# The end of a retention pipeline: order of a bias add, a split scaling, and a softmax in two parts

## What was changed

- Every group: the add of `sb2` on POOL is issued behind the sum with the gate of the next group (`add_sb2`) and no longer between the row scaling and that sum.
- The last group: of its four tiles two are scaled on POOL and two on DVE (`second_norm_half`).
- The softmax is taken in two parts, tiles 0 to 23 and tiles 24 to 31 (`PARTS`). The maximum and the subtraction of the first part stand on DVE ahead of the residual of the last group, its exponential on ACT behind the last SiLU, its sum, reciprocal and products on DVE behind the last row scaling.
- The probabilities are multiplied straight into the search layout `prob_j`, and by a second product into `rows`; before, `prob_j` was copied from `rows`.
- Waits are counted anew: PE turns `prob_j` after the third of four products, the DMA of the table waits for all four.

```diff
--- before.py
+++ after.py
@@ -73,6 +73,7 @@
 PT = 128 // ET
 PK = PT * (ET - 1) + SA
 MID = T // 2
+PARTS = ((0, TG * (NG - 2)), (TG * (NG - 2), NP))
 
 
 def chunk_rows(c):
@@ -319,8 +320,8 @@
                         load_xn(i, p)
 
                 sp.wait_ge(h_copied, NP)
-                sp.wait_ge(hn_ready, NG)
-                sp.wait_ge(pr_ready, 1)
+                sp.wait_ge(hn_ready, NG + 1)
+                sp.wait_ge(pr_ready, 4)
                 sp.dma_start(prob_rows.rearrange("(i p) c -> p i c", p=T2), rows[:, :, :]).then_inc(table_out, 16)
 
                 def load_expert(e, p):
@@ -395,11 +396,14 @@
 
                     pool.wait_ge(rstd_ready, g + 4)
                     r = rstd[(g + 1) % 2][:, LN2]
-                    for u in range(TG):
+                    for u in range(TG if g < NG - 1 else TG // 2):
                         ins = nc.gpsimd.tensor_scalar(rows[:, TG * g + u, 0:D], h_all[:, TG * g + u, :], r[:, u:u + 1], nmr[(g + 1) % 2][:, 1, u:u + 1],
                                                       ALU.mult, ALU.add)
                     ins.then_inc(hn_ready, 1)
-                    pool.wait_ge(hn_ready, g + 1)
+
+                def add_sb2(g):
+
+                    pool.wait_ge(hn_ready, g + 1 if g < NG - 1 else NG + 1)
                     hg = h_all[:, TG * g:TG * g + TG, :]
                     nc.gpsimd.tensor_tensor(hg, hg, sb2[:].unsqueeze(1).to_broadcast([T2, TG, D]), ALU.add).then_inc(sb2_added, 1)
 
@@ -409,6 +413,8 @@
                         second_norm(i - 2)
                     if i <= NG:
                         sum_gate(i - 1)
+                    if i >= 2:
+                        add_sb2(i - 2)
 
                 def add_residual(g, p):
                     pool.wait_ge(shy_taken, g + 1)
@@ -588,6 +594,11 @@
                     act.wait_ge(lg_ready, g + 1)
                     nc.scalar.copy(logit[:, TG * g:TG * g + TG, :], bank[2][0:T2, 0:TG * E].rearrange("p (u e) -> p u e", u=TG)).then_inc(lg_done, 1)
 
+                def exp_logits(r):
+                    act.wait_ge(lx_ready, r + 1)
+                    lo, hi = PARTS[r]
+                    nc.scalar.activation(logit[:, lo:hi, :], logit[:, lo:hi, :], ACT.Exp).then_inc(le_ready, 1)
+
                 act.wait_ge(h_copied, NP)
                 act.wait_ge(wts2_in, WTS2)
                 act.wait_ge(zeroed, 3)
@@ -600,6 +611,8 @@
                         copy_lt(i + 1)
                     if back:
                         silu(i - 1)
+                    if i == NG:
+                        exp_logits(0)
                     if ahead:
                         split_q(i + 1)
                         copy_k(i + 1)
@@ -613,8 +626,7 @@
                     if last:
                         take_logits(i - 2)
 
-                act.wait_ge(lx_ready, 1)
-                nc.scalar.activation(logit[:], logit[:], ACT.Exp).then_inc(le_ready, 1)
+                exp_logits(1)
 
                 def gelu_shared(g, p, first=False):
                     for c in range(HC):
@@ -906,6 +918,47 @@
                     nc.vector.tensor_tensor(hg, bank[0][0:T2, :].rearrange("p (u c) -> p u c", u=TG), hg, ALU.add).then_inc(h2_done, 1)
                     dve.wait_ge(h2_done, g + 1)
 
+                n_steps = 0
+                m = [n_steps]
+
+                def then(ins):
+
+                    m[0] += 1
+                    ins.then_inc(step, 1)
+                    dve.wait_ge(step, m[0])
+
+                def less_max(r):
+
+                    lo, hi = PARTS[r]
+                    dve.wait_ge(lg_done, hi // TG)
+                    then(nc.vector.tensor_reduce(lmax[:, lo:hi], logit[:, lo:hi, :], AX.X, ALU.max))
+                    nc.vector.tensor_tensor(logit[:, lo:hi, :], logit[:, lo:hi, :], lmax[:, lo:hi].unsqueeze(2).to_broadcast([T2, hi - lo, E]),
+                                            ALU.subtract).then_inc(lx_ready, 1)
+
+                def probabilities(r):
+
+                    lo, hi = PARTS[r]
+                    n = hi - lo
+                    dve.wait_ge(le_ready, r + 1)
+                    then(nc.vector.tensor_reduce(lsum[:, lo:hi], logit[:, lo:hi, :], AX.X, ALU.add))
+                    then(nc.vector.reciprocal(lsum[:, lo:hi], lsum[:, lo:hi]))
+                    nc.vector.tensor_tensor(prob_j[:].rearrange("p j (c e) -> p c j e", e=E)[:, lo // TG:hi // TG],
+                                            logit[:, lo:hi, :].rearrange("p (c j) e -> p c j e", j=TG),
+                                            lsum[:, lo:hi].rearrange("p (c j) -> p c j", j=TG).unsqueeze(3).to_broadcast([T2, n // TG, TG, E]),
+                                            ALU.mult).then_inc(pr_ready, 1)
+                    nc.vector.tensor_tensor(rows[:, lo:hi, D:ROW], logit[:, lo:hi, :], lsum[:, lo:hi].unsqueeze(2).to_broadcast([T2, n, E]),
+                                            ALU.mult).then_inc(pr_ready, 1)
+
+                def second_norm_half():
+
+                    g = NG - 1
+                    dve.wait_ge(rstd_ready, NG + 3)
+                    r = rstd[NG % 2][:, LN2]
+                    for u in range(TG // 2, TG):
+                        ins = nc.vector.tensor_scalar(rows[:, TG * g + u, 0:D], h_all[:, TG * g + u, :], r[:, u:u + 1], nmr[NG % 2][:, 1, u:u + 1],
+                                                      ALU.mult, ALU.add)
+                    ins.then_inc(hn_ready, 1)
+
                 for i in range(0, NG + 1):
                     if i < NG:
                         for k in range(4):
@@ -914,30 +967,16 @@
                         group_norm(i - 1)
                     if i + 2 < NG:
                         moments(i + 2, mean_var1)
+                    if i == NG:
+                        less_max(0)
                     if i >= 1:
                         residual(i - 1)
                         moments(i - 1, mean_var2)
                     root(i)
-                n_steps = 0
-                m = [n_steps]
-
-                def then(ins):
-
-                    m[0] += 1
-                    ins.then_inc(step, 1)
-                    dve.wait_ge(step, m[0])
-
-
-                dve.wait_ge(lg_done, NG)
-                then(nc.vector.tensor_reduce(lmax[:], logit[:], AX.X, ALU.max))
-                nc.vector.tensor_tensor(logit[:], logit[:], lmax[:].unsqueeze(2).to_broadcast([T2, NP, E]), ALU.subtract).then_inc(lx_ready, 1)
-                dve.wait_ge(le_ready, 1)
-                then(nc.vector.tensor_reduce(lsum[:], logit[:], AX.X, ALU.add))
-                then(nc.vector.reciprocal(lsum[:], lsum[:]))
-                nc.vector.tensor_tensor(rows[:, :, D:ROW], logit[:], lsum[:].unsqueeze(2).to_broadcast([T2, NP, E]), ALU.mult).then_inc(pr_ready, 1)
-                dve.wait_ge(pr_ready, 1)
-                nc.vector.tensor_copy(prob_j[:].rearrange("p j (c e) -> p c j e", e=E),
-                                      rows[:, :, D:ROW].rearrange("p (c j) e -> p c j e", j=TG)).then_inc(pr_ready, 1)
+                second_norm_half()
+                probabilities(0)
+                less_max(1)
+                probabilities(1)
                 then(nc.vector.memset(thr[:], 0.0))
                 nc.vector.memset(cnt[:, 0:1], float(-(-CAP // EC)))
                 dve.wait_ge(xp_ready, 1)
@@ -1305,7 +1344,7 @@
                     ins.then_inc(wo_ready, 1)
 
                 def turn_hn(g):
-                    pe.wait_ge(hn_ready, g + 1)
+                    pe.wait_ge(hn_ready, g + 1 if g < NG - 1 else NG + 1)
                     if g + 2 < NG:
                         pe.wait_ge(sc_done, 4 * g + 12)
                     if g >= 1:
@@ -1377,7 +1416,7 @@
 
                 shared_hidden(0, 2)
                 shared_hidden(0, 3)
-                pe.wait_ge(pr_ready, 2)
+                pe.wait_ge(pr_ready, 3)
                 for j in range(TG):
                     ins = nc.tensor.transpose(bank[4][:, j * T2:(j + 1) * T2],
                                               prob_j[:, j, :], ident[0:T2, 0:T2])
```

## The program it belongs to

```python
h = tok(x)                                  # 3136 tokens of 128 values
h = h + retention_block(layernorm(h))       # silu(x @ W_G + group_norm(ret)) @ W_O
n = layernorm(h)
probs = softmax(n @ gate_w)                 # 16 experts
scores, tok_idx = top_k(probs.T, 196)       # per expert, over all 3136 tokens
y = (gelu(n[tok_idx] @ w1 + b1) @ w2 + b2) * scores
out = h + scatter_add(y, tok_idx) + gelu(n @ sw1 + sb1) @ sw2 + sb2
```

## Where the time went without the edit

| | before |
|---|---|
| median of 3 runs | 817.86 us (816.3 to 820.21) |
| the profiled execution's own time | 818.68 us |
| its span in the profile | 816.9 us |
| PE busy | 673.8 us (82%) |
| DVE busy | 444.7 us (54%) |
| ACT busy | 363.2 us (44%) |
| POOL busy | 264.2 us (32%) |
| granted TensorE clock, mean of the run | 0.923 |

### One profiled run, no edit

How to read it: one execution, slowest core, us unless ns; L and a number is a source line. 1 busy time by engine, 2 the same in 40 slices (tenths; PEclk the granted TensorE clock), 3 DMA queues, 4 the chain that set the end, 5 groups by cost and what they waited for, 6 DMA issues and landing times.

```text
span 816.9 us, 28306 instructions
## 1 busy us (share of the span) xinstructions
PE 673.8 (82%) x10694; PEld 585.5 (72%) x10694; DVE 444.7 (54%) x1867; ACT 363.2 (44%) x1103; POOL 264.2 (32%) x457
## 2 busy tenths in 40 slices
PE   4989898989899898989898957899957997767671
PEld 4878787878888888888888844666745776656661
DVE  6566666665656565656565742665535788311110
ACT  1264546464646465555555525655413332132230
POOL 2042323232333323232323210213131110677774
PEclk9999999999999999999999979798856999698986
DMA  8821313131323222222222100000002510255531
GB/s 205 179 69 46 88 43 87 43 87 43 80 50 78 52 72 58 70 59 64 66 61 69 36 1 2 2 3 3 2 2 62 160 31 11 72 118 117 142 65 17
DMA packets 38480, 51.38 MB, mean 63 GB/s; under 512 B 12800, under 2 KB 28591, under 8 KB 38429
## 3 DMA queue, kind: packets, MB, share of 16 engines
q1 hardware_dynamic: 33308, 47.24, 23.0%
q0 software_dynamic: 5120, 3.42, 3.0%
HBM read 45.61 MB, written 5.02 MB: 62 GB/s over the span
## 4 chain that ended last, share of the span: by engine, by line
PE 55%; DVE 21%; issue 8%; POOL 6%; DMA 4%; ACT 3%; DVEq 1%; SPq 1%; POOLq 0%; ACTq 0%
PE psum L1120 17%; PE psum L1105 10%; PE psum L1127 6%; DVE probs L733 5%; DVE p_t L746 3%; PE psum L1135 3%; POOL out_dram L436 3%; PE psum L1091 3%; PE psum L1338 2%; DMA idx_b<-in_idx_dram 2%; DVE a_t L769 1%; PE psum L1470 1%; PE psum L1280 1%; POOL tok L428 1%; PE psum L1304 1%
## 5 line engine op out<-in xcount | busy, mean ns | idle before, releaser
L380 POOL TENSOR_SCALAR probs<-probs,p_rec 128x196 f32<-128x196 f32 (+1 forms) x320 | 132.3, 428 | 317.4 <-DVE p_rec L760 317.4
L464 ACT ACTIVATE probs<-probs,neg_max 128x196 f32<-128x196 f32 (+1 forms) x320 | 143.3, 451 | 100.0 <-DVE neg_max L733 100.0
L1120 PE MATMUL psum<-p_t,x_b 32*97 32x160 f32 (+1 forms) x3584 | 140.9, 300 | 48.5 <-DVE p_t L746 48.5
L1120 PEld LDWEIGHTS psum<-p_t,x_b 32*97 32x97 f32 x3584 | 123.9, 161 | 55.2 <-DVE p_t L746 32.0
L733 DVE CUSTOM_DVE_ANT_0 probs<-psum,bias_neg 128x196 f32<-128x196 f32 (+1 forms) x320 | 97.0, 345 | 59.6 <-PE psum L1105 58.9
L1105 PE MATMUL psum<-x_t,g_t 97*128 97x196 f32 (+1 forms) x640 | 122.6, 340 | 0.7 <-DVE g_t L752 0.7
L1105 PEld LDWEIGHTS psum<-x_t,g_t 97*128 97x128 f32 (+1 forms) x640 | 102.9, 185 | 8.3 <-issue 6.1
L746 DVE STREAM_TRANSPOSE p_t<-probs 128x448 f32<-128x448 f32 (+1 forms) x192 | 99.1, 542 | 0.9
L482 ACT COPY px_t<-psum 97x640 f32<-97x640 f32 x64 | 44.3, 692 | 104.9 <-PE psum L1120 104.9
L752 DVE COPY g_t<-psum 97x392 f32<-97x392 f32 x64 | 33.2, 561 | 80.6 <-PE psum L1091 80.6
L1135 PEld LDWEIGHTS psum<-px_t,v_aug 97*64 97x64 f32 x1536 | 50.0, 137 | 18.8 <-issue 18.2
(11 more groups left out here) (207 smaller groups left out, 1016.3 us busy)
## 6 DMA issues: line engine op xcount, KB each, us to landing
x_b<-in_x_b_dram SPq DMA_DIRECT2D x128, 169.8 KB, 3.3
w<-in_w_dram SPq DMA_DIRECT2D x32, 256.0 KB
x_t<-in_x_t_dram SPq DMA_DIRECT2D x32, 147.0 KB, 2.7
idx_b<-in_idx_dram SPq DMA_DIRECT2D x7, 525.2 KB
prob_rows<-rows SPq DMA_DIRECT2D x1, 1764.0 KB
out_dram<-out_g SPq DMA_DIRECT2D x8, 196.0 KB
x_s<-in_x_s_dram SPq DMA_DIRECT2D x32, 36.8 KB, 3.1
b<-in_b_dram SPq DMA_DIRECT2D x16, 49.0 KB
```

The lines of the kernel that those rows point to most:

```text
L380: ins = nc.gpsimd.tensor_scalar(probs[0:m, kp, c, 0:N], probs[0:m, kp, c, 0:N], p_rec[0:m, kp, c:c + 1], 0.0, ALU.mult, ALU.add)
L464: nc.scalar.activation(probs[0:m, kp, c, 0:N], probs[0:m, kp, c, 0:N], ACT.Exp, bias=neg_max[0:m, kp, c:c + 1], scale=-1.0, accum_out=p_su ...
L1120: ins = nc.tensor.matmul(px_bank[r][0:CA, 0:n * SQ], x_b[p][SQ * r:SQ * (r + 1), b, j, :], p_t[b][SQ * r:SQ * (r + 1), 0:n, j * SQ:(j + 1) ...
```

## Expected

Where the change acts, a serial chain through all engines was taken to bound the kernel. Terms: 0.5 + 0.9 + 0.85 + 1.35 - 0.3 = 3.3 us, or 0.4%; predicted 814.4 us, range 812.0 to 817.0.

## Timing with the edit

The edit saved 0.57% of the run time.

| | before | after |
|---|---|---|
| median of 20 runs | 819.22 us (816.17 to 826.41) | 814.77 us (809.47 to 821.63) |
| ratio, with 95% interval | | 0.9943 (0.9918 to 0.9968) |
| span of the profiled execution | 816.9 us | 815.2 us |

The account below looks back on a forecast made before the run.

Parts of the forecast that it names:

- The bias add leaves the chain in the last two groups, 0.5 and 0.9 us: Last two retention groups: moving the 1.27 us add frees about 0.5 us, then 0.9 us; nothing in the middle groups.
- Two of the last four tiles on DVE, 0.85 us: Last row scaling: POOL's 1.75 us for four tiles becomes about 0.9 us with two on DVE, 0.85 us less.
- PE and not the softmax releases the turn, 1.35 us: Between last logits and turn: PE's two shared products release the turn about 3.05 us after the logits, 1.35 us less.
- the 1.9 us estimated: Softmax behind the last logits: with three quarters done early, the remaining quarter of the tiles should need about 1.9 us.
- Half of what the softmax gives up is lost in that wait: Ahead of the turn: waiting for PE's shared products, 2.98 us, loses half of what the softmax itself gives up.
- The turn falls into the low clock, 0.3 us more: At the turn: it may run at PE's low clock, costing 0.3 us more.
- Nothing behind takes it back; search, lists and experts shift as a whole: Behind the turn: no later wait takes back the gain; weights are loaded long before use and later stages shift whole.
- The way to 820 us, a clock that stays low into the search: Search start: PE arrives with more gaps behind it, clock 0.5 lasts some microseconds into the search, time ends at 820 us.

## Afterwards

### Why the prediction was right, and where its terms were off

The prediction was 814.4 us, a gain of 0.4%; the median came to 814.77 us. In time saved it had 3.3 us, and 4.7 us (2.6 to 6.7) were measured. That the two absolute times lie 0.4 us apart is in part luck: the kernel before came to 819.22 us in twenty runs, 1.4 us above the 817.86 us of three runs from which the prediction started, and the gain was larger by the same 1.4 us. The change is 0.57%, just over the 0.5% beyond which the prediction gave it 0.36. The main cause of the measured outcome is what it named: the serial chain from the last groups of the retention to the search became shorter. From the last SiLU but one to the second result of the search (the second time that DVE writes `kept`) it took 37.52 and 39.10 us in two profiles of the kernel before and 35.08 us in both of the kernel after, so 2.4 to 4.0 us are shown there, and up to 0.4 us ahead of it. What the median has beyond that lies within its interval and is not assigned. Ten runs of each part alone could not confirm the parts one by one (0.9975 for the softmax, 1.0011 for the bias add, 1.0002 for the last rows, each with an interval that reaches 1), so their sizes rest on the traces.

- *The bias add leaves the chain in the last two groups, 0.5 and 0.9 us.* Right. The SiLU follows the group norm's product after 1.13 us, where it was 1.54 and 1.97 us, so 0.41 and 0.84 us. With this move alone the gap between the last two SiLUs shrank from 14.01 to 13.16 us. The first term depends on the execution: with the move alone POOL had already been idle for 1.58 us at that place, and nothing was to be won.
- *Two of the last four tiles on DVE, 0.85 us.* Right, 0.80 us: alone it brought the way from the last SiLU to the last logits from 12.49 to 11.69 us. It does more than was foreseen: with the softmax split alone this way grew to 13.17 us, as DVE's products of the early softmax ran beside POOL's four scalings, which took 2.43 and not 1.74 us. With two tiles on POOL these took 0.95 us and were over before DVE's products began, and nothing of that loss was left.
- *PE and not the softmax releases the turn, 1.35 us.* Right in the mechanism. The turn starts 3.04 us behind the start of the last copy of logits, straight behind the two products of 2.98 us, where it was 4.67 us: 1.63 us less. The prediction counted its 4.4 us from 623.25, where the products start, and not from the copy at 622.98, and it let the products run out before the turn; by its count 4.40 us became 2.78 us. With these products put behind the turn, the softmax released it 2.14 us behind the copy (1.87 us by that count), near the 1.9 us estimated.
- *Half of what the softmax gives up is lost in that wait.* Misleading. With the products behind the turn `xp` came 0.85 us earlier, but the second result of the search 0.86 us later. PE needs these 2.98 us before its first count in any case, so no gain was there to be lost. Of the two orders the one that the change has reaches that result earlier.
- *The turn falls into the low clock, 0.3 us more.* This is the term that was mis-sized, and against a second profile of the kernel before it has the wrong sign. The turn did fall into the low clock (0.86 us of matmuls where the first profile has 0.56), so of its 1.63 us 1.33 reached the copy of `xp`. Against the first profile the start of the search lost 0.53 us more (6.30 against 5.77 us from the copy of `xp` to the second result), for which the prediction had no term. But that profile, in which the clock rose 3.8 us behind the last logits, was the favourable case: in a second one of the same kernel, and in two kernels with the same softmax, it rose after 8.4 to 8.8 us; there the way from the last logits to the copy of `xp` took 5.62 or 5.63 us and the next, to the second result, 6.73 to 6.98 us. With the split it rose after 5.8 us in both profiles of the kernel after, and after 3.4 us with the split alone. So behind the last logits the kernel after gains 1.3 us less 0.5 us against the one profile, and 1.7 us and another 0.4 to 0.7 us against the three others, with the place where the clock rises making the difference.
- *Nothing behind takes it back; search, lists and experts shift as a whole.* Right for the search: from the second result to the first list product all kernels take 52.5 us. For the stage from there to the end it is not shown either way: the same instructions took from 128.2 to 130.9 us, the two profiles of the kernel before 130.4 and 130.9 and the two of the kernel after 129.3 and 128.2, but the bias add alone and the last rows alone had 128.7 and 128.4 us there with no gain in the whole time.
- *The way to 820 us, a clock that stays low into the search.* It is not what the change brings; it is what the kernel before already had in three of the four profiles with its softmax.

Open: why the clock rises where it does, and whether the split has a part in it. In the kernel after PE has no pause between the products and the turn, where before it idles 1.42 us, but that this decides it is not borne out: the first profile of the kernel before has this pause and the rise at 3.8 us, and with the products put behind the turn PE waited 2.17 us ahead of the turn and the clock still rose at 5.8 us. Another reading is the clock's course further ahead. It fell to 0.5 about 25 us ahead of the last logits in all three profiles with every part of the change (the third has the products behind the turn), and 27 to 31 us ahead of them in the five others. No run separates the two readings.

### What to carry to other kernels

Before a term is built on the clock in a short serial stretch, look whether the stretch repeats: here one profile had the turn at full clock, and three others with the same softmax had not. Compare gaps between neighbouring landmarks and not absolute places: gains of 0.80 and 0.85 us that ten runs of each kernel could not see stood in the traces, where the gaps repeat to 0.02 us. And when independent work is pulled forward onto an engine that is free, ask which other engine it meets there: the early softmax cost 0.7 us on POOL until the rows that it met were halved.

### What was not expected of the hardware

DVE and POOL held each other up in these traces. A DVE product of 98x384 with two inputs from on-chip memory takes 0.55 us while POOL does nothing (the last line below). With the softmax in two parts alone, a DVE subtraction of that shape took 1.86 us beside POOL's bias add and then the gate sum, and ended at 612.84, 0.42 us behind the end of the sum; the `prob_j` product of the kernel after took 1.29 us beside the bias add. The other way round POOL's four scalings went from 1.74 to 2.43 us, and its bias add from 1.27 to 1.58 us behind a DVE subtraction. These lines of the kernel after show it both ways:

```profile
610.86 1.01 DVE L935 TENSOR_TENSOR logit<-logit,lmax 98x384 f32<-98x384 f32 x1
611.42 1.58 POOL L408 TENSOR_TENSOR h_all<-h_all,sb 98x512 f32<-98x512 f32 x1
...
620.17 1.26 POOL L408 TENSOR_TENSOR h_all<-h_all,sb 98x512 f32<-98x512 f32 x1
...
620.56 1.29 DVE L945 TENSOR_TENSOR prob_j<-logit,lsum 98x384 f32<-98x384 f32 x1
...
621.78 0.55 DVE L949 TENSOR_TENSOR rows<-logit,lsum 98x384 f32<-98x384 f32 x1
```

In the second pair the DVE product ends at 621.85, 0.42 us behind the end of POOL's add at 621.43, although the two overlap for 0.87 us, as if it got through only when POOL was done. The Trainium skill, page "SBUF — State Buffer", section "SBUF: two separate sides", says that the two engines share a pair of ports which is an exclusive lock for the whole instruction, and that a DVE operation with two inputs from SBUF takes part in it when the GpSimd operation reads SBUF; the pairs above agree with it. None of the DVE side's delays lay on the chain; the one on POOL did, in the kernel with the softmax alone.
